# Inverse square roots of five normalisations: a power on GpSimd in place of seed and Newton steps on VectorE

**Profile.** The page is one execution under the profiler, slowest core; times in us unless marked ns, Lnnn a source line. Parts: engine busy times, 40 slices in busy tenths (PEclk is TensorE's granted clock), DMA queues, the critical chain, the costliest instruction groups (busy, mean ns, idle before and its releaser), DMA issues.

```text
span 1662.5 us, 42102 instructions
## 1 busy us (share of the span) xinstructions
PE 1503.4 (90%) x14240; PEld 1046.6 (63%) x14304; DVE 1139.8 (69%) x3522; ACT 873.5 (53%) x1503; POOL 331.1 (20%) x558
## 2 busy tenths in 40 slices
PE   3767899999999999999999999999989999899697
PEld 2555666757676657767576666766757576675455
DVE  5265677887878776667767577765767778675653
ACT  1333556665655655545565554555546465565353
POOL 5010212121212212121121221102122121212120
PEclk9957779997989998778987788887879999889698
DMA  2000000000000000000000000000000000000000
GB/s 81 11 2 11 3 2 12 8 12 9 11 9 11 3 18 3 8 13 9 13 3 7 13 9 13 3 12 9 9 13 3 18 3 11 10 9 2 7 2 13
DMA packets 15248, 17.32 MB, mean 10 GB/s; under 512 B 9008, under 2 KB 10672, under 8 KB 14896
## 3 DMA queue, kind: packets, MB, share of 16 engines
q1 hardware_dynamic: 15024, 14.33, 2.7%
HBM read 9.07 MB, written 4.19 MB: 8 GB/s over the span
## 4 chain that ended last, share of the span: by engine, by line
PE 68%; DVE 17%; issue 7%; ACT 6%; DMA 1%; POOL 0%; DVEq 0%; ACTq 0%; SPq 0%; POOLq 0%
PE bank L1002 8%; PE bank L961 8%; PE bank L975 7%; PE bank L1119 7%; PE bank L989 6%; PE bank L1108 6%; PE bank L1129 4%; PE bank L1011 4%; PE bank L971 3%; PE bank L943 3%; PE bank L1070 2%; PE bank L1038 2%; PE bank L1032 1%; DVE natS L834 1%; PE bank L1082 1%
## 5 line engine op out<-in xcount | busy, mean ns | idle before, releaser
L443 POOL TENSOR_SCALAR_AFFINE_SELECT prob_s<-prob_s 128x512 f32<-128x512 f32 x256 | 163.6, 656 | 801.5 <-ACT prob_s L515 799.4
L515 ACT ACTIVATE prob_x<-bank 77x512 f32<-77x512 f32 x256 | 141.5, 590 | 115.5 <-PE bank L989 114.9
L758 DVE TENSOR_REDUCE nmaxS<-bank 128x4 f32<-128x512 f32 x256 | 170.4, 686 | 38.7 <-PE bank L975 34.4
L515 ACT ACTIVATE prob_s<-bank 128x512 f32<-128x512 f32 x256 | 143.9, 597 | 75.1 <-PE bank L989 73.4
L1129 PE MATMUL bank<-xfT,lw 128*128 128x512 f32 x288 | 148.6, 619 | 0.0
L1108 PEld LDWEIGHTS bank<-lw,act_e 128*128 128x128 f32 x768 | 126.0, 255 | 12.5 <-ACT act_e L602 6.6
L1108 PE MATMUL bank<-lw,act_e 128*128 128x96 f32 x768 | 132.6, 345 | 0.0
L758 DVE TENSOR_REDUCE nmaxX<-bank 128x4 f32<-128x308 f32 x256 | 115.0, 471 | 12.0 <-PE bank L975 8.7
L975 PE MATMUL bank<-stackTSk,stackTSq 48*128 48x128 bf16 x1024 | 106.9, 228 | 15.4 <-issue 11.9
L989 PE MATMUL bank<-stackTXq,stackTXk 50*77 50x128 bf16 x1024 | 104.6, 258 | 12.4 <-DVE nmaxX L758 7.1
L975 PEld LDWEIGHTS bank<-stackTSk,stackTSq 48*128 48x128 bf16 x1024 | 60.2, 98 | 78.8 <-issue 78.8
(11 more groups left out here) (189 smaller groups left out, 3106.5 us busy)
## 6 DMA issues: line engine op xcount, KB each, us to landing
x_in<-x_rows SPq DMA_DIRECT2D x16, 256.0 KB, 2.9
stackTXq<-nmaxTX SPq DMA_DIRECT2D x256, 2.0 KB
stackTSq<-nmaxTS SPq DMA_DIRECT2D x256, 2.0 KB
result<-fin SPq DMA_DIRECT2D x16, 256.0 KB, 2.0
lw<-late SPq DMA_DIRECT2D x1, 1979.0 KB, 8.9
yT<-ctx_cols SPq DMA_DIRECT2D x16, 115.5 KB, 2.6
ew<-early SPq DMA_DIRECT2D x1, 770.0 KB, 4.5
cw<-consts SPq DMA_DIRECT2D x1, 160.0 KB, 4.4
```

Of the source, the lines that this page charges most:

```text
L443: pool.affine_select(out=pv, in_=pv, compare_op=ALU.is_ge, fill=0.0, base=0, pattern=[[0, 4], [1, TOKENS]], channel_multiplier=-1).then_in ...
L515: sc.activation(prob[stage][0:n, b % 2, u, :], src[0:n, :], ACT.Exp, scale=SCALE).then_inc(taken[stage, step], 1)
L758: dve.tensor_reduce(nmax[stage][:, b, 4 * u:4 * u + 4], src[:, 0:4 * n].rearrange("p (i m) -> p i m", i=4), AX_X, ALU.max, negate=True).th ...
```

**Timings so far.**

- time, median of 3: 1673.93 us (1656.67 to 3032.73)
- span of the profiled execution: 1662.5 us
- PE busy: 1503.4 us, 90%
- PEld (weight loads) busy: 1046.6 us, 63%
- DVE (VectorE) busy: 1139.8 us, 69%
- ACT (ScalarE) busy: 873.5 us, 53%
- POOL (GpSimd) busy: 331.1 us, 20%
- chain that ended last: PE 68%, DVE 17%, issue 7%, ACT 6%

**Reference program.**

```python
# x: 64 x 128 tokens x 128, ctx: 64 x 77 x 96, 16 heads of 8
x = x + tanh(g_xattn[0]) * xattn(_layernorm(x), ctx)      # cross attention, then W1, relu, W2
x = x + tanh(g_ffn[0]) * ffn(_layernorm(x))

def _layernorm(x, eps=1e-05):
    m = jnp.mean(x, axis=-1, keepdims=True); v = jnp.var(x, axis=-1, keepdims=True)
    return (x - m) / jnp.sqrt(v + eps)
def _rms(x, w):
    return x * jax.lax.rsqrt(jnp.mean(x * x, axis=-1, keepdims=True) + EPS) * w
# in ffn:
h = _rms(x, n1_w)
q = _rms(heads(wq), qn_w)        # over the 8 of a head
k = _rms(heads(wk), kn_w)
...                              # causal softmax attention, wo, first 32 columns masked
xf = _rms(x, n2_w).reshape(-1, C)
...                              # gate, top 2 of 4 experts, weighted sum
```

**Patch.** The logical shift, the seed and the three Newton steps go, and S.r3 with them. GpSimd adds the epsilon and raises to -0.5 (a tile of constants) in X.xn, S.hn and S.xf, and in a new step S.qr, which stands after S.xl in its list; VectorE waits for S.qr within S.qkn. The two norms in a row (layer norm, then RMS) are taken from the variance v alone: the factor of hn is the power of (1 + RMS_EPS) v + LN_EPS RMS_EPS, that of xl the power of v + LN_EPS. The scaling subtracts the mean and multiplies, where it multiplied and added. S.xl now also waits for all of S.hn. The semaphore counts follow.

```diff
 "DVE":
-        X.s1.3.3 X.nm.3 S.r3+2 S.ln+1 S.gate+2 ...
+        X.s1.3.3 X.nm.3 S.ln+1 S.gate+2 ...
 "POOL":
-        S.mask.3.3+2 S.xf+2 X.xb S.hn+1 S.xl+1 S.mask.0.0+1 ...
+        S.mask.3.3+2 S.xf+2 X.xb S.hn+1 S.xl+1 S.qr+1 S.mask.0.0+1 ...
...
+            pool.memset(minus_half[:], -0.5).then_inc(cleared, 1)
...
                 if (stage, step) == ("X", ("xn",)):
-                    pool.wait_ge(sems["x_ln"], now.at("x_ln", 21))
+                    pool.wait_ge(sems["x_ln"], now.at("x_ln", 8))
...
+                    pool.tensor_scalar(x_small[:, 0, :], x_mv[:, :, 1], LN_EPS, None, ALU.add
+                                       ).then_inc(sems["x_xn"], 1)
+                    pool.wait_ge(sems["x_xn"], now.at("x_xn", 1))
+                    waits_alone(pool)
+                    pool.tensor_tensor(x_small[:, 4, :], x_small[:, 0, :], minus_half[:, 0:GB], ALU.pow
+                                       ).then_inc(sems["x_xn"], 1)
...
                     for b in range(GB):
-                        pool.tensor_scalar(xn[:, b, :], x_in[:, b, :], x_small[:, 4, b:b + 1],
-                                           x_small[:, 5, b:b + 1], ALU.mult, ALU.add).then_inc(sems["x_xn"], 1)
+                        pool.tensor_scalar(xn[:, b, :], x_in[:, b, :], x_mv[:, b, 0:1],
+                                           x_small[:, 4, b:b + 1], ALU.subtract, ALU.mult).then_inc(sems["x_xn"], 1)
...
                 if (stage, step) == ("S", ("hn",)):
...
+                    pool.tensor_scalar(s_small[:, 8, :], s_mv[:, :, 1], 1.0 + RMS_EPS, LN_EPS * RMS_EPS,
+                                       ALU.mult, ALU.add).then_inc(sems["s_h"], 1)
+                    pool.tensor_scalar(s_small[:, 9, :], s_mv[:, :, 1], LN_EPS, None, ALU.add
+                                       ).then_inc(sems["s_h"], 1)
...
+                    pool.tensor_tensor(s_small[:, 10:12, :], s_small[:, 8:10, :],
+                                       minus_half[:, 0:2 * GB].rearrange("p (n b) -> p n b", n=2), ALU.pow
+                                       ).then_inc(sems["s_h"], 1)
...
+                if (stage, step) == ("S", ("qr",)):
+                    pool.wait_ge(sems["s_qn"], now.at("s_qn", 1))
+                    waits_alone(pool)
+                    pool.tensor_scalar(qk_small[:, 0, :], ssq[:], 1.0 / HD, RMS_EPS, ALU.mult, ALU.add
+                                       ).then_inc(sems["s_qr"], 1)
+                    pool.wait_ge(sems["s_qr"], now.at("s_qr", 1))
+                    waits_alone(pool)
+                    pool.tensor_tensor(qk_small[:, 3, :], qk_small[:, 0, :], minus_half[:], ALU.pow
+                                       ).then_inc(sems["s_qr"], 1)
                 if (stage, step) == ("S", ("xf",)):
-                    pool.wait_ge(sems["s_r3"], now.at("s_r3", 12))
+                    pool.wait_ge(sems["s_ss"], now.at("s_ss", GB))
+                    waits_alone(pool)
+                    pool.tensor_scalar(r3_small[:, 0, :], ss3[:], 1.0 / DIM, RMS_EPS, ALU.mult, ALU.add
+                                       ).then_inc(sems["s_r3"], 1)
+                    pool.wait_ge(sems["s_r3"], now.at("s_r3", 1))
+                    waits_alone(pool)
+                    pool.tensor_tensor(r3_small[:, 4, :], r3_small[:, 0, :], minus_half[:, 0:GB], ALU.pow
+                                       ).then_inc(sems["s_r3"], 1)
...
                 elif (stage, kind) == ("S", "qkn"):
...
-                    dve.tensor_scalar(qk_small[:, 0, :], ssq[:], 1.0 / HD, RMS_EPS, ALU.mult, ALU.add
-                            ).then_inc(ch.sem, 1)
-                    dve.wait_ge(ch.sem, ch.next())
-                    rsqrt(ch, qk_small[:, 3, :], qk_small[:, 0, :], qk_small[:, 1, :], qk_small[:, 2, :])
+                    dve.wait_ge(sems["s_qr"], now.at("s_qr", 2))
```

More of the change, by code:

```diff
@@ L32 @@
 SCALE = float(HD) ** -0.5
-RSQRT_SEED = 0x5F3759DF
 Q_FIRST, Q_SECOND, Q_THIRD = (0, 3, 1), (3, 5, 1), (5, 6, 1)
@@ L110 @@
         X.stq.3 X.s1.2.0 X.s1.2.1 S.bt.3+2 X.s1.2.2 X.stk.3 X.s1.2.3 X.s1.3.0 X.nm.2 X.s1.3.1 S.wo+2 X.s1.3.2
-        X.s1.3.3 X.nm.3 S.r3+2 S.ln+1 S.gate+2 X.bt.0 S.g1+2 X.bt.1 M.e1.out+3 S.g2+2 X.bt.2 S.fin+2 X.bt.3 S.qkn+1
+        X.s1.3.3 X.nm.3 S.ln+1 S.gate+2 X.bt.0 S.g1+2 X.bt.1 M.e1.out+3 S.g2+2 X.bt.2 S.fin+2 X.bt.3 S.qkn+1
         M.e0.out+2 S.r.k+1 X.w2 S.r.q+1 S.p3.k+1 S.p3.q+1 S.stk.0+1 S.stq.0+1 S.stk.1+1 S.stq.1+1 S.s1.0.0+1
@@ L116 @@
         X.xn S.mask.1.3+2 S.mask.2.0+2 S.mask.2.1+2 S.mask.2.2+2 S.mask.2.3+2 S.mask.3.0+2 S.mask.3.1+2 S.mask.3.2+2
-        S.mask.3.3+2 S.xf+2 X.xb S.hn+1 S.xl+1 S.mask.0.0+1 S.mask.0.1+1 S.mask.0.2+1 S.mask.0.3+1 S.mask.1.0+1
+        S.mask.3.3+2 S.xf+2 X.xb S.hn+1 S.xl+1 S.qr+1 S.mask.0.0+1 S.mask.0.1+1 S.mask.0.2+1 S.mask.0.3+1 S.mask.1.0+1
         S.mask.1.1+1 S.mask.1.2+1""",
@@ L146 @@
 LOOP = (SPREAD + 2, GROUPS)
-PER = {**{f"{s}_nd{b}": 64 for s in "xs" for b in range(GB)}, "x_load": 16, "y_load": 16, "x_ln": 21, "x_xn": 5, "x_p1": 2, "x_r": 2, "x_p2": 2, "x_p3": 2,
-       "x_nm": 8, "x_rc": 4, "s_ln": 37, "s_h": 9, "s_sq": 1, "s_qn": 16, "s_p1": 2, "s_r": 2,
-       "s_p2": 2, "s_p3": 2, "s_nm": 8, "s_rc": 4, "s_pm": 16, "s_ss": 4, "s_r3": 12, "s_xf": 4,
+PER = {**{f"{s}_nd{b}": 64 for s in "xs" for b in range(GB)}, "x_load": 16, "y_load": 16, "x_ln": 8, "x_xn": 7, "x_p1": 2, "x_r": 2, "x_p2": 2, "x_p3": 2,
+       "x_nm": 8, "x_rc": 4, "s_ln": 8, "s_h": 12, "s_sq": 1, "s_qn": 4, "s_p1": 2, "s_r": 2,
+       "s_p2": 2, "s_p3": 2, "s_nm": 8, "s_rc": 4, "s_pm": 16, "s_ss": 4, "s_qr": 2, "s_r3": 2, "s_xf": 4,
        "s_F": 1, "s_g": 21, "s_ge": 1, "store": 16}
@@ L301, in gated_block @@
         xfT = sb("xfT", [P, GT])
+        minus_half = sb("minus_half", [P, P])
         wts = sb("wts", [P, GB * EXPERTS])
@@ L360, in emit @@
                     if now.had():
-                        sp.wait_ge(sems["x_xn"], now.at("x_xn", 5, back=1))
+                        sp.wait_ge(sems["x_xn"], now.at("x_xn", 7, back=1))
                     sp.dma_start(x_in[:].rearrange("p b d -> p (b d)"),
@@ L401, in _ @@
                 pool.memset(v_nat[s][:, :, :, HD:HD + 1], 1.0).then_inc(cleared, 1)
+            pool.memset(minus_half[:], -0.5).then_inc(cleared, 1)
+            pool.wait_ge(cleared, 11)
             pool.wait_ge(setup, 2)
@@ L409, in emit @@
                     waits_alone(pool)
+                    pool.tensor_scalar(x_small[:, 0, :], x_mv[:, :, 1], LN_EPS, None, ALU.add
[4 more added lines that the diff above has]
+                                       ).then_inc(sems["x_xn"], 1)
+                    pool.wait_ge(sems["x_xn"], now.at("x_xn", 2))
+                    waits_alone(pool)
                     for b in range(GB):
-                        pool.tensor_scalar(xn[:, b, :], x_in[:, b, :], x_small[:, 4, b:b + 1],
-                                           x_small[:, 5, b:b + 1], ALU.mult, ALU.add).then_inc(sems["x_xn"], 1)
+                        pool.tensor_scalar(xn[:, b, :], x_in[:, b, :], x_mv[:, b, 0:1],
+                                           x_small[:, 4, b:b + 1], ALU.subtract, ALU.mult).then_inc(sems["x_xn"], 1)
                 if (stage, step) == ("X", ("xb",)):
@@ L419, in emit @@
                 if (stage, step) == ("S", ("hn",)):
-                    pool.wait_ge(sems["s_ln"], now.at("s_ln", 37))
+                    pool.wait_ge(sems["s_ln"], now.at("s_ln", 8))
                     if now.apart("S", ("hT",)):
@@ L423, in emit @@
                     waits_alone(pool)
+                    pool.tensor_scalar(s_small[:, 8, :], s_mv[:, :, 1], 1.0 + RMS_EPS, LN_EPS * RMS_EPS,
+                                       ALU.mult, ALU.add).then_inc(sems["s_h"], 1)
+                    pool.tensor_scalar(s_small[:, 9, :], s_mv[:, :, 1], LN_EPS, None, ALU.add
+                                       ).then_inc(sems["s_h"], 1)
+                    pool.wait_ge(sems["s_h"], now.at("s_h", 2))
+                    waits_alone(pool)
+                    pool.tensor_tensor(s_small[:, 10:12, :], s_small[:, 8:10, :],
+                                       minus_half[:, 0:2 * GB].rearrange("p (n b) -> p n b", n=2), ALU.pow
+                                       ).then_inc(sems["s_h"], 1)
+                    pool.wait_ge(sems["s_h"], now.at("s_h", 3))
+                    waits_alone(pool)
                     for b in range(GB):
-                        pool.tensor_scalar(hn[:, b, :], x2[:, b, :], s_small[:, 10, b:b + 1],
-                                           s_small[:, 11, b:b + 1], ALU.mult, ALU.add).then_inc(sems["s_h"], 1)
+                        pool.tensor_scalar(hn[:, b, :], x2[:, b, :], s_mv[:, b, 0:1],
+                                           s_small[:, 10, b:b + 1], ALU.subtract, ALU.mult).then_inc(sems["s_h"], 1)
                 if (stage, step) == ("S", ("xl",)):
-                    pool.wait_ge(sems["s_ln"], now.at("s_ln", 37))
+                    pool.wait_ge(sems["s_h"], now.at("s_h", 7))
                     if now.had():
```

(66 more changed lines are left out.)

**Predicted.** TensorE was taken to bound the kernel; 1.2 us a group won directly and as much again by clock, 19 to 38 us off 1662.5 us, gave 1625 to 1643 us. Predicted: 1640 us, between 1595 and 1735 us.

**After the run.** Run time went up by 21.2%.

The changed kernel takes 2015.44 us (median of 4, 2011.53 to 2018.51) against 1669.26 us before, measured on the same chip; the ratio is 1.2118, interval 1.2032 to 1.2205. It is 21% slower.

A forecast was written before the change was run, and what follows sets the result against it.

The forecast's parts named there:

- the price of that power: Query and key norm: the 128-column power on GpSimd was assumed to take about 4 us, as much as it replaces.
- the strongest way to a slower kernel: Query and key norm: power at 10 us, 6 us more a group, about 1740 us; slower by over 2% had chance 0.30.
- no slack behind the norm: TensorE's filler work ends just as partSk comes, so every microsecond beyond the assumed power time is paid 16 times.
- something to win: TensorE's clock dropping less was to win as much again as the 1.2 us a group won directly.
- the other four norms: Layer norms and step after wo lose VectorE operations; 1.2 us a group won directly, query and key norm gaining nothing.
- the three waits that it named: TensorE's waits over two groups: 0.9 us for xfT, 0.4 us for the gate copy, 0.3 us for partSk.
- A count that was off: Query and key norm loses 11 VectorE operations of 128 columns, about 3.7 us with their gaps.

**Why the prediction was wrong.**

**The main cause.** One instruction of the change, the power over 128 columns for the query and key norm, takes 20.8 us on GpSimd, and VectorE stands still for it, 22 us in each of 16 groups, where its own seed and Newton steps took 3.7 us. With that one norm moved and nothing else the kernel took 2004.22 us in one execution; with everything moved but that norm it took 1650.94 us; the kernel before took 1667.75 us beside them. With the same power computed but read by nobody it took 1661.81 us. It is the wait, not the work of GpSimd.

**The failed step: the price of that power.** The prediction assumed about 4 us for it, as much as it replaced, with no row behind the number, and named a price of 10 us as the strongest way to a slower kernel. It measured 20.8 us, five times the assumption and twice the pessimistic case. The nearest row of GpSimd in the trace before, an addition of 512 columns in 1.27 us, says nothing of a power: a column costs 0.16 us for the one and 0.0025 us for the other. The range ended at 1735 us, so that it didn't hold even the 1740 us of that rival, and the 2015.44 us measured lie far outside it.

Operations with two input tensors agree in kind here: 512 columns took 1.28 us on GpSimd (an addition) and 0.69 us on VectorE (a multiplication), a ratio of 1.8. To a power the ratio can't be carried, since here 128 columns took 20.8 us on GpSimd and a whole Newton chain 3.7 us on VectorE.

**Right, but for the place: no slack behind the norm.** The prediction held that TensorE's other work ends just when the norm's result comes, so that each further microsecond is paid 16 times. With the power cut to 32 columns VectorE waited 7.4 us in place of 3.7 us of own work, and the kernel was 50 us slower than with the same change and this norm left on VectorE; 16 x 3.7 = 60 us. The place of the wait was not foreseen. It was to be the transposes of the split keys; in fact TensorE stops earlier in its list, at a matmul whose bank the residual step on VectorE still holds (249.1 us in 14 waits). Everything behind the norm in VectorE's list is late, not only its readers.

**Left out: what the clock costs.** VectorE's extra 18 us in 16 groups make 288 us, and the loss is 346 us. Most of the rest is longer matmuls at a lower clock. The stretch of the wait, the one right behind it, and then the same work in the kernel before (columns: stretch, length, busy times of TensorE, its weight loads, VectorE, ScalarE and GpSimd, then TensorE's clock):

```profile
944.00:967.00 23.00, 10.69 (x54) 6.66 (x52) 1.22 (x1) 5.79 (x9) 21.86 (x4) 0.79 0.00 1
967.00:981.00 14.00, 8.62 (x63) 5.99 (x64) 11.06 (x20) 5.23 (x5) 0.10 (x1) 0.61 0.00 0
```

```profile
799.00:807.00 8.00, 7.71 (x74) 6.35 (x73) 6.65 (x14) 6.17 (x7) 0.00 (x0) 1.00 0.01 2
```

TensorE had stood idle for more than 12 of the 23 us up to 967 and came back at a granted clock of 0.61, mostly the lower level of 1.2 GHz. In the kernel before it was at 1.00, the 2.4 GHz level, at the same point, and the forty transposes that take 2.46 us there took 3.98 us. Over the whole kernel the mean clock fell from 0.856 to 0.781, and busy time grew by 85 us as recorded, or by some 73 us if 12 us without records in the trace before are matmuls (an estimate). The Trainium skill, TensorE: Matmul & The Clock Gate, Part 1, says that the clock has two levels and falls to 1.2 GHz when TensorE idles; the stretch agrees. The prediction had thought of the clock only as something to win.

**Near in size by luck, wrong in kind: the other four norms.** The prediction gave them 1.2 us a group for waits taken away, up to 2.4 us with the clock. Its own rows didn't give 1.2: the three waits that it named are 1.6 us over two groups, 0.8 us a group. With those four alone moved the kernel won 16.8 us, 1.05 us a group (ratio 0.9865, interval 0.9759 to 0.9971). But TensorE's idle time in a group did not fall (5.4 and 5.5 us); the group was shorter at a clock of 0.89 against 0.85. Of the three waits, the one for the transposed expert input went from 8.5 to 9.0 us over the whole kernel and the one for the split keys from 12.5 to 13.0 us; only the one for the gate copy, 1.8 us, went away. The 9.5 us that VectorE saved a group went into its own waits, most into the one for the gate's result, from 25.8 to 116.5 us over the kernel. Part of the win went back to the first norm, whose result comes later from GpSimd: TensorE's wait for it is 36.9 us where it was 21.3 us. Why the clock was higher isn't settled: the times of the two kernels overlap (1635.76 to 1664.22 us and 1652.66 to 1673.65 us), at like clocks the changed one isn't faster (1655.25 us at 0.869, 1652.66 us at 0.865 before), and the trace of each is one execution.

**A count that was off, without effect.** The prediction had the query and key norm lose 11 operations on VectorE. It loses 12; its figure of 3.7 us for them holds.

**What to carry to other kernels.**

Before an operation goes to an engine on which no row shows it, measure that one instruction at its real width: per-column prices of different operations on GpSimd differ by a factor of 64 or more here. A power on GpSimd is cheap where it has few columns (1 us for 4), and its price grows with the column count; a wide one belongs where no engine waits for it (its 20.8 us then cost nothing that could be measured), or stays off GpSimd. When an in-order engine is made to wait, count what stands behind in its list, and add what TensorE's clock loses after the idle time.

**What the runs showed of the hardware.**

- The power on GpSimd takes 1.05, 1.67, 5.45 and 20.8 us for 4, 8, 32 and 128 columns of 128 partitions, a straight line of 0.16 us a column, with hardly any spread (20803 to 20809 ns in 16 executions).
- A scaling on GpSimd by two scalars per partition took 0.45 us as multiply and add and 0.80 us as subtract and multiply, for the same 128 columns. The operations and the tiles of the scalars changed together, so which of the two does it isn't shown. The kernel before and the changed one:

```profile
L425 POOL TENSOR_SCALAR hn<-x,s_small 128x128 f32<-128x128 f32 x64 | 27.9, 450 | 106.7 <-DVE s_small L814 81.4 <-PE bank L989 25.3
```

```profile
L447 POOL TENSOR_SCALAR hn<-x,s_mv,s_small 128x128 f32<-128x128 f32 x64 | 50.2, 796 | 3.8 <-POOL s_small L441 3.8
```

- With a GpSimd power of 20.8 us beside VectorE, a scaling of 512 columns on VectorE took 692 ns as without it. Only VectorE's operations of 128 columns right at the power's start were longer, one of them 0.43 us where it had taken 0.29 us.
- TensorE's mean granted clock differs between executions of the same kernel, and the time with it: 1652.66 us at 0.865 and 1673.24 us at 0.850 for the kernel before.
